# Storing the f16 copies of W2 by rank in a conditioned recurrence

**Trace summary.** One profiled execution on the slowest core, in us unless ns is written; L12 is line 12 of the kernel. 1 busy time (PEld: TensorE's weight loads), 2 busy tenths in 40 slices (PEclk: granted clock), 3 DMA queues, 4 the chain that ended last, 5 costly groups with the idle time before them and its releaser, 6 DMA issues.

```text
span 731.3 us, 45991 instructions
## 1 busy us (share of the span) xinstructions
PE 671.5 (92%) x18840; PEld 629.5 (86%) x18840; DVE 292.0 (40%) x1579; ACT 501.1 (69%) x5151; POOL 6.2 (1%) x18
## 2 busy tenths in 40 slices
PE   6999999999999999999999999999999999999997
PEld 6888888888888888888888888888888888888886
DVE  6633344433343433444433344433443333344332
ACT  6766666666666666666666666666666666666665
POOL 3000000000000000000000000000000000000000
DMA  8000000000000000000000000000000000000000
GB/s 295 8 11 8 9 11 12 9 12 8 9 12 11 10 11 8 9 11 12 9 11 8 9 12 11 9 11 7 9 11 9 12 11 7 10 11 10 8 9 5
DMA packets 12262, 12.36 MB, mean 17 GB/s; under 512 B 1802, under 2 KB 11029, under 8 KB 12057
## 3 DMA queue, kind: packets, MB, share of 16 engines
q1 hardware_dynamic: 11979, 9.46, 4.3%
q0 software_dynamic: 64, 0.00, 0.0%
q10 hardware_dynamic: 14, 0.00, 0.0%
HBM read 7.36 MB, written 2.10 MB: 13 GB/s over the span
## 4 chain that ended last, share of the span: by engine, by line
PE 78%; ACT 14%; issue 5%; DMA 1%; SPq 1%; DVE 0%
PE acc L382 32%; PE acc L302 18%; ACT h_pre L587 14%; PE pre L382 9%; PE pre L302 6%; PE p_w L339 4%; PE pre L355 4%; PE p_w L327 2%; PE p_w L319 2%; DMA w_f<-w_dram 1%; PE pre L352 1%; SPq L232 0%; DVE w_s L862 0%; ACT w_s L647 0%; PE p_w L516 0%
## 5 line engine op out<-in xcount | busy, mean ns | idle before, releaser
L587 ACT ACTIVATE h_pre<-pre 128x2 f16<-128x2 f32 x2046 | 240.7, 170 | 220.5 <-PE pre L382 218.5
L382 PEld LDWEIGHTS acc<-h_pre,wh_s 128*128 128x128 f16 x7161 | 272.6, 105 | 76.8 <-issue 55.7
L382 PE MATMUL acc<-h_pre,wh_s 128*128 128x2 f16 x7161 | 335.5, 165 | 0.0
L762 DVE TENSOR_TENSOR h_lo<-p_f,h_pre 128x4 f16<-128x4 f32 x1024 | 165.8, 162 | 423.3 <-ACT p_f L593 418.4
L298 PEld LDWEIGHTS <-wh_s 128*128 128x128 f16 x3068 | 322.5, 105 | 13.2 <-DVE acc L757 0.4
L382 PE MATMUL pre<-h_rnd,wh_s 128*128 128x2 f16 x3066 | 225.7, 166 | 0.1
L382 PE MATMUL acc<-h_lo,wh_s 128*128 128x2 f16 x3069 | 223.5, 165 | 0.0
L302 PE MATMUL acc<-h_pre,wh_s 128*128 128x2 f16 x1023 | 168.1, 164 | 51.1
L597 ACT ACTIVATE h_f<-acc 128x4 f32<-128x4 f32 x1023 | 186.3, 182 | 0.4 <-PE acc L382 0.4
L595 ACT ACTIVATE h_rnd<-acc 128x4 f16<-128x4 f32 x1021 | 172.5, 169 | 0.0
L302 PE MATMUL acc<-h_lo,wh_s 128*128 128x2 f16 x1023 | 166.8, 163 | 0.0
(11 more groups left out here) (127 smaller groups left out, 238.1 us busy)
## 6 DMA issues: line engine op xcount, KB each, us to landing
w_f<-w_dram SPq DMA_DIRECT2D x8, 512.0 KB, 7.8
x_in<-x_dram SPq DMA_DIRECT2D x32, 64.0 KB, 2.3
out_dram<-o_row SPq DMA_DIRECT2D x63, 32.0 KB, 2.0
w_f<-w_dram SPq DMA_DIRECT2D x1, 256.0 KB, 4.4
base_f<-base_dram SPq DMA_DIRECT2D x1, 256.0 KB, 10.3
wh_f<-wh_dram SPq DMA_DIRECT2D x1, 256.0 KB, 10.5
wx_f<-wx_dram SPq DMA_DIRECT2D x1, 256.0 KB, 11.5
out_dram<-o_row SPq DMA_DIRECT2D x1, 30.0 KB, 2.2
```

The costliest lines, as they stand in the source:

```text
L382: return nc.tensor.matmul(dst, wh_s[:, pw, ki, mo * P:(mo + 1) * P], h[:, par, ki, :], start=False, stop=True, skip_group_check=True)
L587: nc.scalar.activation(h_pre[:, n % 2, m, :], src, func, scale=scale).then_inc(s_hpre[(n // HALF) % 2], 1)
L762: nc.vector.tensor_sub(h_lo[:, par].rearrange("p m b -> p (m b)"), p_f[:, 0:COLS], h_pre[:, par].rearrange("p m b -> p (m b)")).then_inc(s ...
```

**Timings so far.**

- median of 3 runs (lowest to highest): 733.75 us (733.04 to 734.0)
- the profiled execution's own time: 733.06 us
- its span: 731.3 us
- TensorE busy: 671.5 us, 92%
- ScalarE busy: 501.1 us, 69%
- VectorE busy: 292.0 us, 40%
- W2 casts (L647), 7 of 1,024 elements and 2 of 512: 1,051 ns and 616 ns each
- W2 low parts (L862), 7 of 1,024 elements and 2 of 512: 1,263 ns and 685 ns each
- W2 weight loads (L496), 128: 167 ns each, overlapping
- first step of the recurrence (L587): 24.00 us after the span's start

**Reference program.**

```python
# layer 0: RANK = 8, D = 256, w2 is 256 x 4096
ae = _layernorm(ada_emb, ln_g, ln_b)
h = jax.nn.gelu(ae @ w1 + b1, approximate=False)
xw = h @ w2 + b2
x_a, x_b = jnp.split(xw, 2, axis=-1)
x_a = x_a.reshape(b, d, RANK)
x_b = x_b.reshape(b, d, RANK)
layer = base_layer[None, :, :] + jnp.einsum('bdr,bkr->bdk', x_a, x_b)
out = jnp.einsum('btc,bco->bto', x, layer)
return x + out
...
# layer 1
xW = jnp.einsum('ntd,dh->nth', x, Wx) + b
...
next_h = jnp.tanh(prev_h @ Wh + xw)      # 1024 steps, one after the other
...
x = x + layer0(x, cond)
x = x + layer1(x, cond)
```

**Change tried.** The f16 copies of W2 get a layout of (q, r, channel), so that the 128 weights of a product are adjacent in a partition, where they lay 16 bytes apart. The cast and the low part of a piece write in that order and read the f32 W2, which keeps its layout, at a stride of eight elements, 32 bytes. The number of instructions, elements and semaphores is the same.

```diff
--- before.py
+++ after.py
@@ -90,7 +90,7 @@
         ae = sb("ae", [P, NM, NB])
         hid = sb("hid", [P, NM, NB])
         hid_s = sb("hid_s", [P, NM, 2, NB], F16)
-        w2_s = sb("w2_s", [P, 2, NM, 2 * D * RANK], F16)
+        w2_s = sb("w2_s", [P, 2, NM, 4, RANK, P], F16)
         b2_q = sb("b2_q", [4, P * RANK])
         ab_f = sb("ab_f", [P, 4, NB, RANK])
         ab_st = sb("ab_st", [P, 4, NB, 4, RANK], F16)
@@ -492,8 +492,7 @@
                     pe.wait_ge(ready, n + 1 if n < len(W2_PIECES) - 1 else len(W2_PARTS))
                     for r in range(RANK):
                         c = 64 + (q * RANK + r) * 2 * NB
-                        w = w2_s[:, pw, k, columns(q)].rearrange("p (d r) -> p r d", r=RANK)
-                        last = nc.tensor.matmul(acc[0][:, c:c + 2 * NB], w[:, r, :],
+                        last = nc.tensor.matmul(acc[0][:, c:c + 2 * NB], w2_s[:, pw, k, q, r, :],
                                                 hid_s[:, k].rearrange("p s b -> p (s b)"),
                                                 start=False, stop=True, skip_group_check=True)
             last.then_inc(s_abcol, 1)
@@ -644,7 +643,7 @@
                 q, k, d0, d1 = W2_PARTS[n]
                 part = columns(q, d0, d1)
                 act.wait_ge(s_w2[min(n, len(W2_PIECES) - 1)], 16)
-                nc.scalar.copy(w2_s[:, 0, k, part], w2_f[:, k, part]).then_inc(s_w2hi, 1)
+                nc.scalar.copy(w2_s[:, 0, k, q, :, d0:d1], w2_f[:, k, part].rearrange("p (d r) -> p r d", r=RANK)).then_inc(s_w2hi, 1)
 
             w2_high(0)
             act.wait_ge(s_hmm, 1)
@@ -859,7 +858,8 @@
                 q, k, d0, d1 = W2_PARTS[n]
                 part = columns(q, d0, d1)
                 dve.wait_ge(s_w2hi, n + 1)
-                nc.vector.tensor_sub(w2_s[:, 1, k, part], w2_f[:, k, part], w2_s[:, 0, k, part]).then_inc(s_w2lo, 1)
+                nc.vector.tensor_sub(w2_s[:, 1, k, q, :, d0:d1], w2_f[:, k, part].rearrange("p (d r) -> p r d", r=RANK),
+                                     w2_s[:, 0, k, q, :, d0:d1]).then_inc(s_w2lo, 1)
 
             dve.wait_ge(s_b2turn, 1)
             pab = acc[0][:, 64:64 + 4 * RANK * 2 * NB].rearrange("p (c s b) -> p s b c", s=2, b=NB)
```

**Forecast.** The prediction took the set-up chain as the bound where the change acts, with VectorE ending last. It summed 733.75 + 5.5 + 0.4 - 0.1 = 739.6 us and, leaning upward, predicted 739.7 us, range 738.3 to 743.0.

**Effect.** Change in run time: +0.84%.

The changed kernel takes 739.71 us (median of 4 runs, 739.33 to 740.39) against 733.62 us for the kernel before, measured beside it (4 runs, 733.04 to 734.0). The ratio is 1.0084, 95% interval [1.0072, 1.0096]: 6.1 us slower. The profiled execution took 740.0 us, its span is 738.2 us; of the kernel before it was 733.06 and 731.3 us. This pair of profiles thus lies 6.9 us apart, 0.8 us more than the medians. The diff takes away one line of the product loop, so that what was L496, L516, L647 and L862 is now L495, L515, L646 and L861.

What follows compares the result with a forecast made beforehand.

Steps and rivals of the forecast that it cites:

- The low parts are on the path and back to back: Set-up, VectorE from 10.18 to 18.96 us: practically never idle, so extra low-part time is paid for six and two halves.
- The price of the stride on VectorE: W2's low parts: a strided read costs 0.76 ns an element more, +0.78 us per 1,024 elements, +0.39 us per 512.
- The forecast term of 5.5 us: VectorE's low parts after 10.18 us: extra cost of strided reads, 6 x 0.78 + 2 x 0.39 = 5.5 us.
- The delay of the second low part: Set-up: the second cast's strided read, at half VectorE's premium as an estimate, starts the low-part row 0.4 us later.
- Later casts stay ahead of VectorE: ScalarE's casts of W2 after the second: they stay ahead of VectorE if they cost no more than 2 us.
- The model of a loss on VectorE alone: Set-up: VectorE's low parts carry the loss, 5.5 us; casts only delay their start, 0.4 us.
- The weight loads buy at most 0.1 us: Last eight products on W2: some 0.2 us faster, but base products wait for the base's low part; at most 0.1 gained.
- The rival: W2's strided reads: rows of 128 run at full rate, time ends at 733.6 us; within 0.2% had chance 0.06.
- The sum of 739.6 us: Whole kernel: 733.75 us before, plus 5.5 for low parts, plus 0.4 for the second cast, minus 0.1 for weight loads.
- some slack: Set-up, first low part of W2: it has some slack before the hidden layer; no size given.

**Why the prediction was right, and where it was not.**

The main cause of the 6.1 us is that in the new layout both ScalarE's cast (the high f16 part of W2) and VectorE's subtraction (the low part) read the f32 matrix one element at a time at a stride of 32 bytes, in the set-up stage ahead of the recurrence. With both reads strided each of these engines works practically without a pause up to the stage's end, and everything behind waits for them. The cast of 1,024 elements went from 1.05 to 2.04 us, the low part from 1.26 to 2.00 us. With both reads contiguous and the new layout kept (its copies hold W2's columns in another order, so it is a measurement and no repair), the kernel took 733.62 us, as before (ratio 1.0003, interval 0.9993 to 1.0013).

- **The low parts are on the path and back to back, so their extra time is paid in full: right in the main.** The last one ended at 26.00 us where it had ended at 18.96, and the products of the base layer behind it started 7.0 us later in the profiles. But the prediction left out that in the kernel before the arrival of W2 had nearly VectorE's pace. VectorE had a gap of 0.1 us at 16.4 us, in which it waited for a cast and the cast for the landing of the seventh piece (15.42 us), and that gap took up a little of the extra time.
- **The price of the stride on VectorE, 0.76 ns an element from the loop's subtraction of 128 elements (284 ns contiguous, 381 ns at a stride of 16 bytes): right.** Here it measured (2,004 - 1,068) / 512 = 1.83 ns an element at 32 bytes, against (1,225 - 688) / 512 = 1.05 ns with the low part's read alone made contiguous: 0.78 ns. Twice the stride cost the same. The forecast term of 5.5 us came out as 2.22 + 2.97 = 5.2 us, 0.27 us less: 0.10 us is the gap at 16.4 us, and 0.17 us is one low part that had already taken 1.40 us in the kernel before, in place of the 1.23 us of an undisturbed one.
- **The delay of the second low part, 0.4 us: mis-sized.** The prediction took what the stride costs ScalarE as half of what it costs VectorE, an estimate with no row of ScalarE behind it. The cast cost 0.99 us more, above VectorE's 0.78. The second low part started 1.79 us later in the profile, 0.98 us of it from the cast and 0.81 us from its later start, mostly a wait of 0.63 us for the piece to land. In five other profiled executions, the kernel before among them, the second cast started between 9.09 and 10.44 us, so how much of the 0.81 us the change makes is not shown.
- **"Later casts stay ahead of VectorE as long as they cost no more than 2 us": the condition was not met, and the step failed.** At 2.04 us the casts ran at VectorE's pace and not ahead of it, and the chain of waits went through them up to 18.1 us. With the strided read left in the casts alone the kernel still took 738.55 us, with it in the low parts alone 738.75 us. The model of a loss on VectorE alone came near the total because both engines slowed to about the same 2.0 us a piece.
- **The weight loads buy at most 0.1 us: right, and it was nothing.** They fell from 167 to 106 ns, and the last eight products on W2 took 0.38 us in place of 0.66: 0.28 us less, where the prediction expected some 0.2. TensorE turned all of it into waiting: the products of the base layer, which come next, start 0.14 us after the low part of the base layer's matrix (26.60 to 26.74 us) and not when the last eight products end.
- **The rival, that the long rows of 128 elements would be read at the full rate, so that the time stays at 733.6 us: refuted** by the low part of 2.00 us. It is the single f32 at each stop that costs: with two adjacent f32 at each stop the cast took 1.14 us, the low part 1.23 us, and the kernel 733.49 us.

The sum of 739.6 us was near the measured 739.71 partly by luck, since two errors offset each other: in the profiles the low parts' term was 0.3 us too large and the cast's 0.6 us too small. The medians say the same. Strided reads in the low parts alone cost 5.1 us, where the prediction had 5.5, and strided casts added 739.71 - 738.75 = 1.0 us to that, where it had 0.4.

**What to carry to other kernels.**

Before a layout is changed for the engine that reads the copy, price the strided access that moves to the engines that make the copy; here VectorE had a gap of 0.1 us in nine, and whatever TensorE saved became waiting. If a permutation has to be done in the copy, keep two adjacent f32 together: here that gave the same fast weight loads at no cost in time. Where two engines work as a pipeline on the same pieces, slowing either can cost nearly as much as slowing both: here 4.9 and 5.1 us against 6.1. Making one engine's read contiguous got back only 1.2 or 1.0 us, which says little of what that read costs.

**What the runs showed beyond that.**

Read one f32 at a time at a stride of 32 bytes, both engines come to nearly the same rate, though their own rates differ: ScalarE from (1,051 - 616) / 512 = 0.85 to (2,041 - 1,110) / 512 = 1.82 ns an element, VectorE from 1.05 to 1.83 ns. So ScalarE, the faster one, loses more.

The longer low part also held up GpSimd's small work on the bias of the recurrence, and through it VectorE. In the timeline of the changed kernel:

```profile
8.03 1.99 DVE L861 TENSOR_TENSOR w_s<-w_f,w_s 128x1024 f16<-128x1024 f32 x1 [1.33 <-ACT w_s L646]
...
8.27 2.24 POOL L286 TENSOR_TENSOR b_rest<-b_row,b_parts 1x256 f32<-1x256 f32 x1
...
9.94 0.58 DVE L872 TENSOR_TENSOR hid_s<-hid,hid_s 128x4 f16<-128x4 f32 x1
```

The GpSimd subtraction of 256 elements took 2.24 us where it took 0.66 us in the kernel before; it began inside the low part and ended 0.49 us after it. VectorE's next operation, of four elements, took 0.58 us where it took 0.16, and both ended together at 10.5 us. With the low part's read alone made contiguous the same two took 1.56 and 0.53 us, around a low part that ended at 9.31 us.

It goes the other way round too. In the kernel before, the second low part began at 10.18 us, inside another GpSimd subtraction (9.83 to 10.50 us), and took 1.40 us in place of 1.23. With strided reads in the low parts alone it began at 10.56 us, inside the same subtraction (10.49 to 11.15 us), and took 2.38 us in place of 2.0. In the changed kernel it began after it and took 2.00 us. So a little of the 5.1 us of the kernel with strided low parts alone is this overlap.

The Trainium skill, SBUF — State Buffer, section "SBUF: two separate sides", states that a VectorE operation with two sources in SBUF and a GpSimd operation that reads SBUF take a shared pair of ports as a lock: whichever starts first has it for its whole instruction. The trace agrees in that the operation that started second ended late each time.

The longer first cast, the longer first low part and this overlap together made the first products on W2 start 1.1 us later (10.58 against 9.47 us). The prediction's "some slack" for the first low part was thus used up: the hidden layer was ready at 9.27 us and the low part ended at 10.02. It did not reach the end of the stage, since the chain of waits does not pass there.
